# Scores of the first image kept in 16 planes, and column tiles of 7 rows by 56 columns, in a kernel of four image layers

**Trace summary.** One profiled execution on the slowest core, in us unless ns is written; L12 is line 12 of the kernel. 1 busy time (PEld: TensorE's weight loads), 2 busy tenths in 40 slices (PEclk: granted clock), 3 DMA queues, 4 the chain that ended last, 5 costly groups with the idle time before them and its releaser, 6 DMA issues.

```text
span 3307.2 us, 86927 instructions
## 1 busy us (share of the span) xinstructions
PE 2917.0 (88%) x39132; PEld 1179.9 (36%) x39132; DVE 2271.3 (69%) x1977; ACT 2041.0 (62%) x2317; POOL 23.2 (1%) x67
## 2 busy tenths in 40 slices
PE   4884799989999899989998999989998999899944
PEld 3552333333333333333333333333333333333312
DVE  6747994889768895789678975889589940320224
ACT  1102876677758676767757775767676766767413
POOL 0000000000000000000000000000000000000000
PEclk9987899999999999999999999999999999999977
DMA  3002566567766867477657666676757555765566
GB/s 59 10 0 40 79 80 79 80 89 99 84 80 79 113 70 95 65 99 94 85 70 99 94 84 80 79 109 75 93 74 106 79 79 70 98 95 77 70 128 119
DMA packets 95700, 269.67 MB, mean 82 GB/s; under 512 B 79824, under 2 KB 80592, under 8 KB 83408
## 3 DMA queue, kind: packets, MB, share of 16 engines
q1 hardware_dynamic: 95312, 263.86, 59.7%
HBM read 23.01 MB, written 12.85 MB: 11 GB/s over the span
## 4 chain that ended last, share of the span: by engine, by line
PE 72%; DVE 10%; ACT 8%; issue 7%; SPq 1%; DMA 1%; POOL 0%; DVEq 0%; ACTq 0%; POOLq 0%
PE conv_banks L810 42%; PE conv_banks L823 19%; PE conv_banks L843 5%; ACT pair L669 4%; ACT half L669 3%; PE side_banks L737 2%; DVE half L996 2%; PE side_banks L771 1%; PE stat_bank L781 1%; DVE pair L996 1%; ACT scores L655 1%; PE conv_banks L897 1%; DVE score_max L1019 1%; DVE scores L1011 1%; DVE scores L1009 1%
## 5 line engine op out<-in xcount | busy, mean ns | idle before, releaser
L810 PE MATMUL conv_banks<-pair,w_cells 128*32 128x392 f32 x17664 | 1563.1, 503 | 47.6 <-issue 33.8
L669 ACT ACTIVATE pair<-conv_banks,b_cells 32x784 f32<-32x784 f32 x1316 | 1234.6, 938 | 598.8 <-PE conv_banks L823 534.2
L823 PE MATMUL conv_banks<-half,w_cells 64*32 64x392 f32 x18432 | 886.2, 511 | 137.6 <-ACT pair L669 62.4
L810 PEld LDWEIGHTS conv_banks<-pair,w_cells 128*32 128x32 f32 x17664 | 538.5, 109 | 1015.6 <-issue 954.2
L669 ACT ACTIVATE half<-conv_banks,b_cells 32x392 f32<-32x392 f32 (+1 forms) x780 | 528.1, 677 | 207.0 <-PE conv_banks L823 125.9
L823 PEld LDWEIGHTS conv_banks<-half,w_cells 64*32 64x32 f32 x18432 | 334.9, 107 | 669.3 <-issue 635.4
L996 DVE TENSOR_SCALAR half<-conv_banks,b_cells 32x392 f32<-32x392 f32 (+1 forms) x180 | 114.4, 635 | 337.2 <-PE conv_banks L823 175.9
L996 DVE TENSOR_SCALAR pair<-conv_banks,b_cells 32x784 f32<-32x784 f32 x220 | 227.5, 1034 | 110.0 <-PE conv_banks L823 99.7
L1009 DVE TENSOR_TENSOR scores<-qkv 128x1792 f32<-128x1792 f32 x104 | 210.2, 2021 | 127.8 <-ACT qkv L650 127.6
L655 ACT ACTIVATE scores<-scores 128x1792 f32<-128x1792 f32 x104 | 176.8, 1700 | 75.3 <-DVE scores L1021 73.5
L1019 DVE TENSOR_REDUCE score_max<-scores 128x112 f32<-128x1792 f32 x104 | 210.1, 2020 | 9.7
(11 more groups left out here) (89 smaller groups left out, 1054.5 us busy)
## 6 DMA issues: line engine op xcount, KB each, us to landing
pair<-pair SPq DMA_DIRECT2D x384, 391.9 KB, 8.6
half<-half SPq DMA_DIRECT2D x352, 192.4 KB, 5.4
x_block<-in_x SPq DMA_DIRECT2D x64, 98.0 KB, 5.2
stream<-in_x SPq DMA_DIRECT2D x64, 98.0 KB, 4.9
x_scratch<-stream SPq DMA_DIRECT2D x8, 784.0 KB, 7.6
pair<-x_scratch SPq DMA_DIRECT2D x8, 784.0 KB, 16.0
out_dram<-pair SPq DMA_DIRECT2D x32, 196.0 KB, 4.2
half<-half SPq DMA_DIRECT2D x176, 7.1 KB, 4.6
```

What stands on the lines that cost most here:

```text
L669: done = nc.scalar.activation(dst, src, ACT.Relu, bias=b_ap)
L810: done = nc.tensor.matmul(conv_ps[32 * q:32 * q + 32, n + b, 0:QN], w, P[row][:, QG * s:QG * (s + 1), QX * q + kx:QX * (q + 1) + kx], star ...
L823: done = nc.tensor.matmul(conv_ps[32 * q:32 * q + 32, n + h, 0:QN], w_all[rows, at:at + 32], T[rows, QG * u:QG * (u + 1), QX * q + kx:QX * ...
```

**Timings so far.**

| | us |
|---|---|
| median of 3 executions (lowest, highest) | 3304.93 (3297.85, 3307.24) |
| the profiled execution's own time | 3308.96 |
| span from its first to its last instruction | 3307.2 |
| PE busy | 2917.0 (88%) |
| DVE busy | 2271.3 (69%) |
| ACT busy | 2041.0 (62%) |

**Computes.**

```python
# layer 0: windows of 4 x 4 pixels (P * P = 16), 16 heads of one channel each
attn = jnp.einsum('bhnpd,bhnqd->bhnpq', q, k) * scale
bias = (rel_pos_h[_REL_IDX[0]] + rel_pos_w[_REL_IDX[1]]).reshape(P * P, P * P)
attn = jax.nn.softmax(attn + bias, axis=-1)
out = jnp.einsum('bhnpq,bhnqd->bhnpd', attn, v)
...
# layer 2: 4 columns by 4 rows of cells, 48 channels in and out each
def _cell(w, bias, ins):
    ...
    y = lax.conv_general_dilated(x, w, window_strides=(1, 1), padding='SAME', ...)
    y = jax.nn.relu(y + bias[None, :, None, None])
    right, up, down = jnp.split(y, 3, axis=1)
    return (right, up, down)
...
x = x + _L0_conv_ref(_gn(x), ...)
x = x + _L1_conv_ref(_gn(x), L1_conv_weight)
x = x + _L2_conv_ref(_gn(x), L2_conv_W, L2_conv_b)
x = x + _L3_conv_ref(_gn(x), ...)
```

**Patch.** Two things change.

First, the scores of the first image are stored in 16 planes, one for each key b: a chunk's buffer is (b, 224 queries) where it was (query, b). The 224 columns that a matmul of first_sums reads for one b are now neighbours. The instructions of first_scores are written out for the new layout: the bias relb, stored with b innermost, is read with b outermost, so its elements are taken 16 apart; the maximum over b reads the 16 planes, 224 elements apart. The maximum is written as before, the subtraction and the exponential walk along planes in runs of 112, and first_weigh walks along whole planes.

Second, a column tile q of a unit takes a block of 7 rows (BG) by 56 columns (BX), 392 pixels as before. This is so in the matmuls (L810, L823) and in the emptying by ACT and DVE.

The number and the order of the instructions on each engine stay what they were; only access patterns differ. The last cell and layer 1 keep their tiles.

```diff
--- before.py
+++ after.py
@@ -47,6 +47,8 @@
 QG = G // NQ
 QX = W // NQ
 QN = QG * QX
+BG = QG // 2
+BX = W // 2
 
 
 def cell_outs(col, row):
@@ -320,14 +322,15 @@
 
         E_LEN = SW * WPX * WPX
         spare = [P[r][:].rearrange("p g x -> p (g x)") for r in range(2)]
-        first_chunk_E = [E[:]] + [
-            spare[r][0:BP, 0:2 * E_LEN].rearrange("p (s w a) -> p s w a", s=SUBS, w=SW) for r in range(2)]
+        first_chunk_E = [E[:].rearrange("p s w a -> p (s w a)").rearrange("p (b n) -> p b n", b=WPX)] + [
+            spare[r][0:BP, 0:2 * E_LEN].rearrange("p (b n) -> p b n", b=WPX) for r in range(2)]
         eye = spare[1][0:BP, 2 * E_LEN:2 * E_LEN + BP]
         first_xn = [spare[0][0:BP, 2 * E_LEN + h * CHUNK:2 * E_LEN + (h + 1) * CHUNK] for h in range(2)]
         first_den = spare[0][0:BP, 2 * E_LEN + 2 * CHUNK:2 * E_LEN + 3 * CHUNK]
 
         def first_E(j):
-            return first_chunk_E[j // SUBS % 3][:, j % SUBS]
+            lo = j % SUBS * SW * WPX
+            return first_chunk_E[j // SUBS % 3][:, :, lo:lo + SW * WPX]
 
         def row_max(m):
             return m[:].unsqueeze(2).to_broadcast([BP, SW * WPX, WPX])
@@ -423,22 +426,24 @@
             far = has_single(*cell)
             for q in quarters:
                 at = slice(32 * q, 32 * q + 32)
-                cols = slice(1 + QX * q, 1 + QX * (q + 1))
+                top = BG * (q // 2)
+                cols = slice(1 + BX * (q % 2), 1 + BX * (q % 2 + 1))
                 b_ap = b_cell[at, bias:bias + 1]
                 if key[0] == "half" and far:
                     for h in range(2):
-                        yield (S[key[1]][64 * h:64 * h + 32, QG * u:QG * (u + 1), cols],
-                               conv_ps[at, n + h, 0:QN].rearrange("p (g j) -> p g j", j=QX), b_ap)
+                        yield (S[key[1]][64 * h:64 * h + 32, QG * u + top:QG * u + top + BG, cols],
+                               conv_ps[at, n + h, 0:QN].rearrange("p (g j) -> p g j", j=BX), b_ap)
                     continue
                 if key[0] == "half":
-                    dst = S[key[1]][64 * u:64 * u + 32, :, cols].rearrange("p (b g) j -> p b g j", b=2)
+                    dst = S[key[1]][64 * u:64 * u + 32, :, cols].rearrange("p (b g) j -> p b g j", b=2
+                                                                           )[:, :, top:top + BG]
                 else:
                     own = P[key[1]][32 * key[2]:32 * key[2] + 32, :, cols]
                     if far:
-                        dst = own.rearrange("p (b g) j -> p b g j", b=2)[:, :, QG * u:QG * (u + 1), :]
+                        dst = own.rearrange("p (b g) j -> p b g j", b=2)[:, :, QG * u + top:QG * u + top + BG]
                     else:
-                        dst = own[:, HG * u:HG * (u + 1), :].rearrange("p (b g) j -> p b g j", b=2)
-                yield dst, conv_ps[at, n:n + 2, 0:QN].rearrange("p b (g j) -> p b g j", j=QX), b_ap
+                        dst = own[:, HG * u:HG * (u + 1), :].rearrange("p (b g) j -> p b g j", b=2)[:, :, top:top + BG]
+                yield dst, conv_ps[at, n:n + 2, 0:QN].rearrange("p b (g j) -> p b g j", j=BX), b_ap
 
         def send_half(eng, key):
             T, s = S[key[1]], halo[key]
@@ -808,7 +813,8 @@
                     for b, s in enumerate(strips):
                         for q in range(NQ):
                             done = nc.tensor.matmul(conv_ps[32 * q:32 * q + 32, n + b, 0:QN], w,
-                                                    P[row][:, QG * s:QG * (s + 1), QX * q + kx:QX * (q + 1) + kx],
+                                                    P[row][:, QG * s + BG * (q // 2):QG * s + BG * (q // 2 + 1),
+                                                           BX * (q % 2) + kx:BX * (q % 2 + 1) + kx],
                                                     start=kx == 0, stop=kx == 2 and not single)
                 if single and first:
                     wait_halos(pe, m, cell, ("half",))
@@ -821,7 +827,8 @@
                         for h in range(2):
                             rows = slice(64 * h, 64 * h + 64)
                             done = nc.tensor.matmul(conv_ps[32 * q:32 * q + 32, n + h, 0:QN], w_all[rows, at:at + 32],
-                                                    T[rows, QG * u:QG * (u + 1), QX * q + kx:QX * (q + 1) + kx],
+                                                    T[rows, QG * u + BG * (q // 2):QG * u + BG * (q // 2 + 1),
+                                                      BX * (q % 2) + kx:BX * (q % 2 + 1) + kx],
                                                     start=kx == 0 and not has_pair(*cell), stop=kx == 2)
                 return done
 
@@ -838,9 +845,9 @@
             pe.wait_ge(consts_in, N_CONST * 16)
             def first_sums(kind, k, done_sem):
 
-                e = first_chunk_E[k % 3].rearrange("p s w (a b) -> p (s w a) b", b=WPX)
+                e = first_chunk_E[k % 3]
                 for b in range(WPX):
-                    done = nc.tensor.matmul(first_sum(kind, k), eye, e[:, :, b], start=b == 0, stop=b == WPX - 1)
+                    done = nc.tensor.matmul(first_sum(kind, k), eye, e[:, b], start=b == 0, stop=b == WPX - 1)
                 done.then_inc(done_sem, 1)
 
             def first_num(k):
@@ -1067,15 +1074,31 @@
 
                 if k >= 3:
                     dve.wait_ge(first_num_done, k - 2)
+                dve.wait_ge(qkv_ready, k + 1)
                 for s in range(SUBS):
                     j = SUBS * k + s
-                    scores(0, j, first, first_E(j), mx)
+                    e = first_E(j)
+                    lo, hi = s * SW * WPX, (s + 1) * SW * WPX
+                    shape = [BP, WPX, SW, WPX]
+                    q = QKV[:, k % 2, 0, lo:hi].rearrange("p (w a) -> p w a", a=WPX).unsqueeze(1).to_broadcast(shape)
+                    key = QKV[:, k % 2, 1, lo:hi].rearrange("p (w b) -> p b w", b=WPX).unsqueeze(3).to_broadcast(shape)
+                    rel = relb[:].rearrange("p (a b) -> p b a", b=WPX).unsqueeze(2).to_broadcast(shape)
+                    e4 = e.rearrange("p b (w a) -> p b w a", a=WPX)
+                    first.inc(nc.vector.tensor_tensor(e4, q, key, ALU.mult))
+                    first.wait()
+                    first.inc(nc.vector.tensor_tensor(e4, e4, rel, ALU.add))
+                    first.wait()
+                    dve.wait_ge(scores_ready, j)
+                    first.inc(nc.vector.tensor_reduce(mx[:], e.rearrange("p b n -> p n b"), AX.X, ALU.max))
+                    first.wait()
+                    nc.vector.tensor_tensor(e, e, mx[:].unsqueeze(1).to_broadcast([BP, WPX, SW * WPX]), ALU.subtract
+                                            ).then_inc(scores_ready, 1)
 
             def first_weigh(k):
 
-                e4 = first_chunk_E[k % 3].rearrange("p s w (a b) -> p (s w) a b", a=WPX)
-                v = QKV[:, k % 2, 2, :].rearrange("p (w a) -> p w a", a=WPX).unsqueeze(2).to_broadcast(
-                    [BP, SUBS * SW, WPX, WPX])
+                e4 = first_chunk_E[k % 3].rearrange("p b (w a) -> p b w a", a=WPX)
+                v = QKV[:, k % 2, 2, :].rearrange("p (w b) -> p b w", b=WPX).unsqueeze(3).to_broadcast(
+                    [BP, WPX, SUBS * SW, WPX])
                 dve.wait_ge(first_den_done, k + 1)
                 nc.vector.tensor_tensor(e4, e4, v, ALU.mult).then_inc(first_weighted, 1)
 
```

**Forecast.** It took PE's unit matmuls to bound most of the kernel, and PE's far-reading sums the first image's stage. 16 + 18.6 + 2 = 37 us off 3309.0 gave 3272, median 3268, stated as 3269; range 3236 to 3296.

**After the run.** Run time went down by 1.1%.

Four executions of the changed kernel have a median of 3267.5 us (3260.65 to 3271.97) against 3303.26 for before, a ratio of 0.9891 (95% interval 0.9867 to 0.9915): 36 us faster. The profiled execution took 3265.59 us, with a span of 3263.8, 43 less than before's; single executions of either kernel differ by 10 us, so part of that 43 is scatter.

A forecast was written before the change was run, and what follows sets the result against it.

The forecast's parts named there:

- What bounds the stage: First image's stage: DVE waits for PE's sums in each chunk; with planes the stage ends 16 us earlier.
- The sums: PE's identity sums: 32 records go from 12.3 to 6.4 us, slower after idle time, with 3 us allowed for that.
- x, the price of a far read on DVE: First image's addition and maximum: each far-reading instruction gets 1.2 us longer, 28 in the stage.
- The odd rounds: Unit matmuls with kx = 1: an odd start costs 20 ns a round, 10 with 7 rows; 18.6 us saved.
- The share on the path: Unit matmuls: 0.89 of the saving on L810 and 0.71 of that on L823 count on the chain.
- The emptying: Units' emptying: ACT saves 9 ns an instruction (0 to 27), 2 us in all; DVE saves nothing.
- The sum: Whole kernel: 16 + 18.6 + 2 = 37 us off the profiled execution; forecast median 3269 us.

The follow-up runs named there:

- the experiment on steps: Changed kernel, first image's addition and maximum reading cells' weights at steps of 1 to 224 elements: 2.02 us at steps 1 and 2, 4.6 at 24.
- e6: Kernel before, unit matmuls' taps starting at elements 0, 0 and 2 in place of 0, 1 and 2, no row odd: 3270.4 us, ratio 0.9907.
- The three experiments on the start of a row: Taps starting all even or all odd in the kernel before (ratios 0.9907, 1.0188), and all odd in the changed kernel (0.9961, also to before).

**Why the prediction was right, by its own steps.**

- **What bounds the stage.** Right: DVE waited for PE's reading of far elements, and afterwards PE waits for DVE. The end of the stage was put 16 us sooner and came 16.1 sooner (255.87 to 239.73). Weigh(5), put at 169.6 + 7 x 4.8 = 203.2, began at 202.19.
- **The sums.** Taken at 0.20 us a record, 6.4 a sum; 6.23 at full clock. That they would be slower after idle time, and hidden, was right: 8.98 us, 3 us allowed for it. From weigh(5) to weigh(6), where it isn't hidden, 19.97 us (17.6 + 2 forecast). The last sum of all, charged at 6.4, took 7.10.
- **x, the price of a far read on DVE.** The step on which all hung: 1.2 us taken, 1.19 (3214 - 2025) and 1.19 (3209 - 2020) measured. The value was in part luck, in three ways. PE's 1.7 ns an element was set against DVE's 1.13, which has the fixed part of an instruction in it; that gave 1.0 us, and 0.2 were then added as a lean to the ratio of 1.9, with no row that says how far to lean. Set against DVE's 1.04 for each more element, the same 1.7 would have given 1.18. That DVE's far reads take PE's time for an element was an analogy: they do here, (3209 - 2020) / 1792 + 1.04 is 1.7 ns. And the price depends on the step, while the trace before held only PE's step of 16. The 1.73 ns that the Trainium skill gives for one source hopping 4 KiB at every element (Vector Engine (DVE) Microarchitecture Reference, section 5.2) agrees with these rows. Its 2.50 at 24 words is given for both sources or the destination alone; in the experiment on steps one far source was enough for it, (4.63 - 2.02) us / 1792 = 1.46 ns above 1.04. The Trainium skill's rule in that section, that full rate needs runs of two or more adjacent words, does not hold at step 2 in that experiment, which costs nothing.
- **The odd rounds.** 20 ns a round, half of it to be saved. The changed kernel's four rounds of kx = 1 have weight loads from 1183.41 to 1184.76, and those of the earlier trace rows went on to 1204.70:

```profile
1183.41 0.13 PEld L815 LDWEIGHTS conv_banks<-pair,w_cells 128*32 128x32 f32 x4 [0.20 <-issue]
...
1184.76 0.13 PEld L815 LDWEIGHTS conv_banks<-pair,w_cells 128*32 128x32 f32 x4 [0.21 <-issue]
```

```profile
1204.70 0.12 PEld L810 LDWEIGHTS conv_banks<-pair,w_cells 128*32 128x32 f32 x4 [0.22 <-issue]
```

  That is 0.338 us a round where it was 0.347 ((1204.70 - 1203.31) / 4 in the kernel before), 9 to 10 ns saved. On the path, tiles alone gave 20 us (15 to 25) against 18.6 + 2. The experiments agree: all odd starts together were worth 31 us (e6), of which wide tiles save half, and ACT gets some 2. The busy time of the pairs fell by 20.7 us, with tiles alone by 18.3 (to 1544.8), where 14.7 was reckoned; no run separates that difference from scatter.
- **The share on the path.** 0.89 and 0.71, read from the chain. The three experiments on the start of a row bear it out as far as they can: 56 to 65 us by it against 62, 28 against 23, 32 against 31. The 23 is a difference between kernels that ran at different times, each against its own executions of before, and known to some 9 us.
- **The emptying.** ACT's term was 9 ns (0 to 27); 16 measured. No run tells whether ACT pays for the number of rows or for their odd start. DVE's was nothing, and was nothing. PE's idle time before the halves grew from 137.6 to 142.2 us, far less than its busy time fell, so ACT and DVE did not take the gain back.
- **The sum.** 37 us forecast, 36 measured, and 3269 us against 3267.5. The two parts came out one by one too: 16 for the planes, 20 for the tiles.

**What to carry to other kernels.**

Ask of a slow matmul whether it has the same rate at both levels of the granted clock. Here it had, its operand's layout was what bound it, and with neighbours side by side a sum went from 12.3 to 6.2 us. A new layout moves the far reads to another engine, so count them there, by the step: a step of 2 fp32 elements was free, one of 3 took 1.3 times as long, most others 1.6 times, 20 took 1.9 times and 24 took 2.3 times. A small table read at a far step by a long instruction was worth one copy into the right order (16 us for one copy of 256 elements), and the maximum over planes was cheaper as four halvings of whole planes than as one far-reading reduction (2.5 us against 3.2).

**What the runs showed of the hardware that was not expected.**

The price of DVE's far reads is not even in the step: 3.1 to 3.4 us for 4 to 16 and for 32 to 224, but 3.9 at 20 and 4.6 at 24. And the far reads are a little slower in some places than in others with the same step: in the changed kernel the maximum took 3.15 us at 62.16, 87.90 and 197.06, while PE stood idle, and 3.27 at 51.66 and 77.36, while PE's sums ran.

```profile
30.54 3.15 DVE L1092 TENSOR_REDUCE score_max<-scores 128x112 f32<-128x1792 f32 x1
...
51.66 3.27 DVE L1092 TENSOR_REDUCE score_max<-pair 128x112 f32<-128x1792 f32 x1
...
62.16 3.15 DVE L1092 TENSOR_REDUCE score_max<-pair 128x112 f32<-128x1792 f32 x1
```

The slow ones are the first halves of their chunks and the fast ones the second, so the half itself could be the cause; but at 30.54, in a first half before any sum of PE had run, it took 3.15. That PE's reading is the cause was still only seen to go together; no run took it away. It does not explain the step of 24: PE stood idle when that maximum ran, from 145.64 on.
